# First convolution of a two-layer network: transposes of the strip move into the banks of the logits, V gets a third bank

## The chip, the cores and the metric

The program runs on one core of a Trainium2 chip. The metric is the device time of one execution in microseconds (us); lower is better. The engines go by their short names: PE is TensorE (matrix products and transposes), PEld its weight loads, DVE is VectorE, ACT is ScalarE, POOL is GpSimd, SP is SyncE, which here issues the DMAs. PSUM, the memory that PE writes into, has eight banks of 128 x 512 float32; they are what this change deals out anew.

## What is computed

Two layers, each a convolution-like attention and a mixture of experts, on x of shape (4, 128, 128, 128), all in float32. The change lies in the first convolution alone, which is this, with K = 3, K2 = 9, 4 heads of 32 channels:

```python
x = x + _L0_conv_ref(_ln_c(x), w_qkv, w_v, w_proj)

att = softmax((x @ w_qkv.T).reshape(B, N, HEADS, K2, K2) * scale)   # 324 logits a pixel
v = patches(x)                                                      # 9 neighbours of each pixel
v = jnp.einsum('pij,bnpj->bnpi', w_v, v)
out = jnp.einsum('bhnpq,bhnqd->bhnpd', att, v)
# out is added into the 9 places around each pixel, then projected
return jnp.einsum('bhwc,oc->bhwo', y, w_proj)
```

## The kernel before

The function `conv0_phase` goes over the images in strips of eight rows of pixels, one strip a step, 68 steps (`STEPS0`). The loop body holds four steps (`RING`, written out one after the other on every engine), and the loop turns 17 times. In one step three strips are in work: the strip that comes in is normalised (DVE statistics, ACT `normal`) and transposed (PE `turn_x`, ACT `keep_x`); the strip before it gets its logits (PE `logits`), its softmax (DVE, ACT `exps`) and sends its attention weights to HBM and back (SP, lines 206 to 215) in the layout of bands; the strip before that has its V computed (PE `fill`), copied out of PSUM (ACT `keep_fill`) and multiplied with the bands (DVE `bands`, PE `accumulate`). A finished strip is projected (PE `project`) and added to x (DVE `add_z`).

Each engine runs its own instructions in the order in which they are written, and semaphores hold one engine back for another. So the order of the work is fixed by hand. On PE a step is: for each quarter k of 0 to 3 and each i of 0 to 3, `logits` (only in the first eight of the sixteen), one `fill` (in two places of quarter 1 a second one, 18 in all), `accumulate`; `turn_x(0)` comes between fill 14 and its accumulate, `turn_x(1)` between fill 16 and its accumulate, `project(0)` after accumulate (2, 0), `project(1)` after accumulate (3, 0). On ACT `keep_x(0)` follows `keep_fill` 15, and `keep_x(1)` follows `keep_fill` 17, the last of the step.

The eight banks before: two for `acc` (accumulate), two for `v` (the fills in turn), two for `logit` (the eight rows of logits in turn), one for `turn` (both halves of the transposed strip), one for `z`. What matters of the semaphores:

- `v_kept` counts the copies of V out of PSUM. Fill f waits until fill f - 2 has been copied (line 520 ff.).
- `xT_kept` counts `keep_x`, two a step; it starts at 2. `turn_x(g)` waits for `s * 2 + g + 2`: the second half waits until ACT has copied the first half out of the one bank. `logits(r)` waits for `s * 2 + 1 + r // 4`: rows 0 to 3 for the first half of the strip that came in one step before, rows 4 to 7 for the second.
- `logits_read` counts the rows of logits that DVE has read; a row waits until the row two before it has been read.

A row of logits in the rows below is PE line 510, a fill 528, accumulate 550 and 558, project 577, turn_x 569; keep_fill is ACT line 440, normal 452, keep_x 462; a row of logits read is DVE lines 318 and 319, a band 225. Every float32 matrix product of the program stands twice in the trace, so a fill (16 products) is x32.

Of the kernel before, what the change touches and what calls it, by code (L numbers as in the profile page):

```python
# [8 lines left out]
ACT = mybir.ActivationFunctionType  # L9
AXX = mybir.AxisListType.X  # L10

B, H, W, C = 4, 128, 128, 128
# [10 lines left out]
SROWS = 8  # L23
# [53 lines left out]
def conv0_phase(nc, xp, wqkvT, wvT, wprojT, x1):  # L77
# [7 lines left out]
    with ExitStack() as ctx:  # L85
        ph = Phase(nc, ctx, "c0")
# [7 lines left out]
        ident = sb("ident", [128, 128])  # L94
# [14 lines left out]
        xhat = sb("xhat", [128, SROWS, C])  # L109
# [12 lines left out]
        Y = [sb(f"Y{i}", [128, SROWS + 2, W + 2]) for i in range(2)]  # L122

        acc_ps = ph.banks("acc", 2)
        v_ps = ph.banks("v", 2)
        logit_ps = ph.banks("logit", 2)
        turn_ps, = ph.banks("turn", 1)
        z_ps, = ph.banks("z", 1)

        att_hbm = [nc.dram_tensor(f"att_hbm{i}", [TILES, 4, SROWS, K2 * NPH], F32, kind="Internal").ap() for i in range(2)]  # L130
# [17 lines left out]
        xT_kept = sem("xT_kept")  # L148
        edges_ready = sem("edges_ready")
        logits_made = sem("logits_made")  # L150
        logits_read = sem("logits_read")
# [3 lines left out]
        v_kept = sem("v_kept")  # L155
# [12 lines left out]
        FILLS = [(0, 0), (0, 1), (0, 2), (0, 3), (1, 0), (1, 4), (1, 1), (1, 5), (1, 2), (1, 3),  # L168
                 (2, 0), (2, 1), (2, 2), (2, 3), (3, 0), (3, 1), (3, 2), (3, 3)]
        NF = len(FILLS)  # L170
        DVE_CHAIN = 20

        def fills_before(k):

            return sum(q < k for q, _ in FILLS)
# [243 lines left out]
        @block.scalar  # L419
        def _(act):  # L420
            act.wait_ge(consts_d, 2)
            act.sem_inc(v_kept, 2)
            act.sem_inc(xT_kept, 2)
            with act.Fori(0, STEPS0 // RING, 1) as turn:
                for slot in range(RING):
                    it, u = turn * (RING // 2) + slot // 2, slot % 2
                    s = it * 2 + u

                    def keep_fill(f):

                        k, i = FILLS[f]
                        act.wait_ge(v_made, s * NF + f + 1)
                        if i < 4:
                            act.wait_ge(acc_made, s * 4 + k)
                            half_q, g = divmod(i, 2)
                            dst = V[k % 2][:, g, 4 * half_q:4 * half_q + 4, :]
                        else:
                            act.wait_ge(acc_made, s * 4 + 1)
                            dst = V8[:, 4 * (i - 4):4 * (i - 4) + 4, :]
                        act.activation(dst.rearrange("p j c -> p (j c)"), v_ps[f % 2][:], ACT.Copy).then_inc(v_kept, 1)  # L440

                    def exps(g):

                        act.wait_ge(logits_read, s * SROWS + 4 * g + 4)
                        rows = slice(4 * g, 4 * g + 4)
                        act.activation(expo[:, rows], expo[:, rows], ACT.Exp, scale=float(HD0) ** -0.5).then_inc(exp_ready, 1)

                    def normal(r):

                        act.wait_ge(shift_ready, s + 1)  # L450
                        act.wait_ge(xT_turned, s * 2)
                        last = act.activation(xhat[:, r, :], xin[u][:, r, :], ACT.Identity, bias=shift[:, r:r + 1], scale=rstd[:, r:r + 1])
                        if r % 4 == 3:
                            last.then_inc(xhat_ready, 1)

                    def keep_x(g):

                        act.wait_ge(xT_turned, s * 2 + g + 1)
                        for di in (1, 0, 2):

                            first, end = max(4 * g, di - 1), min(4 * g + 4, SROWS + di - 1)
                            last = act.activation(xT[slot][di][:, 1:W + 1, first + 1 - di:end + 1 - di],  # L462
                                                  turn_ps[:].rearrange("c (w r) -> c w r", r=4)[:, :, first - 4 * g:end - 4 * g], ACT.Copy)
                        last.then_inc(xT_kept, 1)

                    def keep_acc(k):


                        out, at = Y[u if k >= 0 else 1 - u], QCOLS * (k % QUARTERS)
                        first = 2 if at else 0  # L470
                        src = acc_ps[(k + 1) % 2][:, 0:REGION].rearrange("c (r w) -> c r w", w=QCOLS + 2)
                        act.wait_ge(acc_made, s * 4 + k + 2)
                        if k == 0:
                            act.wait_ge(y_ready, s + 1)
                            act.wait_ge(z_made, s * 2)
                        act.activation(out[:, :, at + first:at + QCOLS + 2], src[:, :, first:QCOLS + 2], ACT.Copy).then_inc(acc_copied, 1)

                    for f, (k, i) in enumerate(FILLS):
                        if i == 0:
                            keep_acc(k - 2)  # L480
                        keep_fill(f)
                        if (k, i) == (1, 4):
                            exps(0)
                        if (k, i) == (2, 0):
                            exps(1)
                        if (k, i) in ((2, 1), (2, 2), (2, 3), (3, 0)):
                            r = 2 * ((2, 1), (2, 2), (2, 3), (3, 0)).index((k, i))
                            normal(r)
                            normal(r + 1)
                        if (k, i) in ((3, 1), (3, 3)):  # L490
                            keep_x(i // 2)

        @block.tensor
        def _(pe):
# [3 lines left out]
            with pe.Fori(0, STEPS0 // RING, 1) as turn:  # L498
                for slot in range(RING):
                    it, u = turn * (RING // 2) + slot // 2, slot % 2  # L500
                    s = it * 2 + u
                    old = 1 - u

                    def logits(r):

                        pe.wait_ge(logits_read, s * SROWS + max(r - 1, 0))
                        pe.wait_ge(xT_kept, s * 2 + 1 + r // 4)
                        for g in range(4):
                            rot = (K2 - (6 * r + g) % K2) % K2
                            last = pe.matmul(logit_ps[r % 2][32 * g:32 * g + 32, 0:QK].rearrange("t (q s) -> t q s", s=K2),  # L510
                                             xT[slot - 1][1][:, 1 + g:1 + W:4, r],
                                             wrot[:, :, :, rot:rot + K2].rearrange("c q h s -> c (q h) s"),
                                             start=True, stop=True, tile_position=(0, 32 * g), skip_group_check=True)
                        last.then_inc(logits_made, 1)

                    def fill(f):

                        k, i = FILLS[f]
                        pe.wait_ge(edges_ready, s)
                        pe.wait_ge(v_kept, s * NF + f + 1)  # L520
                        for t in range(4):
                            for p in range(4):
                                if i < 4:
                                    q, j = 4 * (i % 2) + p, QTILES * k + 4 * (i // 2) + t
                                else:
                                    q, j = 8, QTILES * p + 4 * (i - 4) + t
                                di, dj = divmod(q, K)
                                last = pe.matmul(v_ps[f % 2][32 * p:32 * p + 32, C * t:C * t + C],  # L528
                                                 xT[slot - 2][di][:, 4 * j + dj:4 * j + dj + 4, :].rearrange("c w r -> c (w r)"), wv_sb[:, q, :],
                                                 start=True, stop=True, tile_position=(0, 32 * p), skip_group_check=True)  # L530
                        last.then_inc(v_made, 1)

                    def accumulate(k, i):
# [4 lines left out]
                        if i == 0:  # L538
                            pe.wait_ge(acc_kept, s * 4 + k)
                            pe.wait_ge(band_d, (s * 4 + k) * 2 - (1 if k else 0))  # L540
                            pe.wait_ge(v_kept, s * NF + fills_before(k) + 2)
                        if i == 2:
                            pe.wait_ge(band_d, (s * 4 + k) * 2)
                        if (k, i) == (1, 3):
                            pe.wait_ge(band8_ready, s + 1)
                            pe.wait_ge(v_kept, s * NF + 10)
                        for j in (2 * i, 2 * i + 1):
                            for g in range(2):
                                for h in range(HEADS0):
# [14 lines left out]
                    def turn_x(g):  # L564

                        pe.wait_ge(xhat_ready, s * 2 + g + 1)
                        pe.wait_ge(xT_kept, s * 2 + g + 2)
                        for r in range(4):
                            last = pe.transpose(turn_ps[:, r:4 * W:4], xhat[:, 4 * g + r, :], ident[:])
                        last.then_inc(xT_turned, 1)  # L570

                    def project(g):
# [8 lines left out]
                    f = 0  # L581
                    for k in range(QUARTERS):
                        for i in range(4):
# [3 lines left out]
                            f += 1  # L587
                            if f < NF and FILLS[f][1] >= 4:
                                fill(f)
# [1125 lines left out]
```

## Time and profile before

| | us |
|---|---|
| median of 3 runs | 9226.78 |
| lowest and highest of them | 9221.49, 9232.55 |
| the profiled execution, its own time | 9221.83 |
| its span, first to last instruction | 9220.1 |
| of which the first convolution, about | 43 to 3345 |

The profile is one execution. A row of its timeline merges neighbouring instructions of one line and one engine; the number in brackets is the time for which the engine stood idle before, and behind the arrow is who ended that. "issue" stands where the engine waited for nothing that the profile shows. The waits view adds such idle times up. A wait is put down to the semaphore that came last.

### The profile page before, as it was taken

What the parts mean: (1) busy time and instruction counts of PE and PEld (TensorE: products, weight loads), DVE (VectorE), ACT (ScalarE), POOL (GpSimd) and SP (SyncE); (2) the same over time, 40 slices, a digit from 0 to 9 for tenths busy, and PEclk for the clock granted to TensorE, in tenths of its full rate; (3) what the DMA queues carried; (4) which work ended last, traced back from release to release, by engine and by line L of the source; (5) the groups of instructions that cost most, each with busy time, mean ns of one, the idle gap of its engine ahead of it and who ended that gap; (6) DMA issues with size and microseconds to landing.
All of it is one profiled execution on the core that took longest, in us unless ns stands there. A gap on an engine that the chain in (4) does not pass through costs nothing. (4 is left out here: it accounts for less than half of the span.)

```text
span 9220.1 us, 369245 instructions
## 1 busy us (share of the span) xinstructions
PE 7440.9 (81%) x141914; PEld 5663.8 (61%) x141914; DVE 6360.1 (69%) x22166; ACT 4884.0 (53%) x15035; POOL 2844.0 (31%) x2469
## 2 busy tenths in 40 slices
PE   6888888888888866393998979897989899895658
PEld 5667776776677742292666656665666566662248
DVE  8888887888878879802666656665666566668941
ACT  3444444444444433200887868786878688783300
POOL 0000000000000012202665656564656556562211
PEclk9999999999999975555999989998999899995555
DMA  3333333333333332330111111011111111112232
GB/s 79 92 93 89 93 92 92 91 92 91 93 91 87 94 85 80 84 109 17 27 25 34 25 32 30 23 31 26 30 30 30 29 27 25 34 25 69 82 99 65
DMA packets 1115597, 563.39 MB, mean 61 GB/s; under 512 B 455664, under 2 KB 1077812, under 8 KB 1113840
## 3 DMA queue, kind: packets, MB, share of 16 engines
q1 hardware_dynamic: 1109744, 535.27, 22.8%
q8 instruction: 1166, 19.10, 0.9%
q0 software_dynamic: 4096, 4.17, 0.2%
q14 instruction: 591, 4.84, 0.2%
HBM read 375.83 MB, written 162.33 MB: 58 GB/s over the span
## 5 line engine op out<-in xcount | busy, mean ns | idle before, releaser
L1342 POOL TENSOR_TENSOR c_prob<-c_prob,c_inv 128x784 f32<-128x784 f32 x1024 | 1530.3, 1494 | 1487.0 <-DVE c_inv L1457 1487.0
L1539 ACT ACTIVATE c_prob<-c_score,c_low 128x196 f32<-128x196 f32 x4096 | 1815.4, 454 | 88.0 <-DVE c_low L1397 88.0
L528 PE MATMUL c_v_ps<-c_wv,c_xT 128*32 128x128 f32 x39168 | 1432.5, 283 | 163.4 <-issue 162.9
L440 ACT ACTIVATE c_V<-c_v_ps 128x512 f32<-128x512 f32 x1224 | 734.6, 600 | 1563.2 <-PE c_v_ps L528 1561.3
L528 PEld LDWEIGHTS c_v_ps<-c_wv,c_xT 128*32 128x32 f32 x39168 | 1170.0, 114 | 415.3 <-issue 290.3
L225 DVE TENSOR_TENSOR c_band<-c_A,c_mask 128x2016 f32<-128x2016 f32 x612 | 1365.6, 2250 | 0.6 <-DMA c_A<-att_hbm 0.6
L1579 PE MATMUL c_probT_ps<-c_ident,c_prob 128*98 128x128 f32 x8192 | 1137.4, 283 | 0.0
L1579 PEld LDWEIGHTS c_probT_ps<-c_ident,c_prob 128*98 128x98 f32 x8192 | 873.8, 130 | 239.8 <-issue 216.8
L1457 DVE RECIPROCAL c_inv<-c_total 128x4 f32<-128x4 f32 x1024 | 179.6, 175 | 1158.2 <-ACT c_prob L1539 634.3
L1527 ACT ACTIVATE c_probT<-c_probT_ps 98x512 f32<-98x512 f32 x1024 | 613.0, 599 | 582.8 <-PE c_probT_ps L1579 582.8
L1397 DVE CUSTOM_DVE_ANT_0 c_score<-c_score_ps,c_bias_in 128x196 f32<-128x196 f32 x3072 | 906.6, 351 | 0.0
L550 PE MATMUL c_acc_ps<-c_band,c_V 128*32 128x60 f32 x34816 | 750.4, 221 | 106.1 <-issue 94.4
L1539 ACT ACTIVATION_READ_ACCUMULATOR c_prob<-c_score,c_low 128x1 f32 x4096 | 812.0, 198 | 0.0
L257 POOL TENSOR_TENSOR c_xT<-c_xT,c_keep 128x128 f32<-128x128 f32 x68 | 32.4, 477 | 2472.5 <-ACT c_xT L462 2472.5
L550 PEld LDWEIGHTS c_acc_ps<-c_band,c_V 128*32 128x32 f32 x34816 | 653.4, 113 | 165.2 <-issue 145.6
L1568 PE MATMUL c_score_ps<-c_kwin,c_q_pair 32*128 32x196 f32 x8192 | 650.6, 388 | 106.7 <-DVE c_low L1397 91.5
L1475 DVE COPY c_probT<-c_probT_ps 98x512 f32<-98x512 f32 x1024 | 701.1, 685 | 30.9 <-PE c_probT_ps L1579 30.7
L1637 PE MATMUL c_both_ps<-c_probT,c_value 128*32 128x128 f32 x16384 | 667.3, 281 | 1.4 <-ACT c_attT L1553 1.4
L1624 PE MATMUL c_both_ps<-c_wv,c_xwin 128*98 128x128 f32 x4096 | 652.9, 283 | 13.0 <-ACT c_attT L1553 13.0
L1568 PEld LDWEIGHTS c_score_ps<-c_kwin,c_q_pair 32*128 32x128 f32 x8192 | 329.9, 188 | 486.6 <-issue 317.4
L318 DVE TENSOR_REDUCE c_peak<-c_logit_ps 128x36 f32<-128x324 f32 x544 | 267.9, 492 | 466.7 <-PE c_logit_ps L510 460.7
L510 PE MATMUL c_logit_ps<-c_wrot,c_xT 128*32 128x324 f32 x4352 | 478.6, 507 | 103.4 <-issue 60.7
(203 smaller groups left out, 12532.8 us busy)
## 6 DMA issues: line engine op xcount, KB each, us to landing
att_hbm<-c_att SPq DMA_DIRECT2D x136, 648.0 KB
c_A<-att_hbm SPq DMA_DIRECT2D x1088, 72.0 KB, 2.3
c_xs<-x SPq DMA_DIRECT2D x72, 512.0 KB, 4.6
c_xin<-xp SPq DMA_DIRECT2D x69, 512.0 KB, 5.8
c_xres<-xp SPq DMA_DIRECT2D x68, 512.0 KB
x<-c_xout SPq DMA_DIRECT2D x68, 512.0 KB
f_xg<-x SPq DMA_DIRECT2D x68, 512.0 KB, 4.1
f_xg<-out SPq DMA_DIRECT2D x68, 512.0 KB, 4.0
```

The source lines that it names most:

```text
L225: return dve.tensor_tensor(out.rearrange("p j (r s) -> p j r s", s=K2), bcast(src.rearrange("p (j s) -> p j s", s=K2), 2, BAND // K2), bca ...
L440: act.activation(dst.rearrange("p j c -> p (j c)"), v_ps[f % 2][:], ACT.Copy).then_inc(v_kept, 1)
L528: last = pe.matmul(v_ps[f % 2][32 * p:32 * p + 32, C * t:C * t + C], xT[slot - 2][di][:, 4 * j + dj:4 * j + dj + 4, :].rearrange("c w r -> ...
L550: pe.matmul(place_of[32 * h:32 * h + 32, :, 4 * j:4 * j + 6], V[(k - 1) % 2][:, g, j, 32 * h:32 * h + 32], band[(k - 1) % 2][:, j, g, h, 0 ...
L1342: pool.tensor_tensor(prob[m % 4][:], prob[m % 4][:], bcast(inv[m % 4][:], 2, NKEY), ALU.mult).then_inc(prob_ready, 1)
L1397: last = dve.tensor_tensor_reduce(score[i % 2][:, p, :], score_ps[p][:, 0:NKEY], bias_of(i)[:, p].rearrange("q k r -> q (k r)"), 1.0, MASK ...
L1475: dve.tensor_copy(probT[m % 2][0:KHALF, 2:4].rearrange("k p h q -> k (p h q)"), probT_ps[1][0:KHALF, :]).then_inc(probT_kept_d, 1)
L1539: last = act.activation(prob[m % 4][:, p, :], score[m % 2][:, p, :], ACT.Exp, bias=low[m % 4][:, p:p + 1], scale=-1.0, accum_out=total[m % ...
L1568: last = pe.matmul(score_ps[p][:, 0:NKEY], q_pair[u % 2][32 * p:32 * p + 32, bc].rearrange("c h q -> c (h q)"), kwin[u % SLOTS][32 * p:32 ...
L1579: last = pe.transpose(probT_ps[half][0:KHALF, at:at + 128], prob[m % 4][:, p, KHALF * k:KHALF * k + KHALF], ident[:])
L1624: last = pe.matmul(value_ps[0:KHALF, C * k:C * k + C], xwin[v % SLOTS][:, BS * vc + WIN // 2 * k:BS * vc + WIN // 2 * (k + 1), :].rearrang ...
L1637: last = pe.matmul(att_ps[32 * p:32 * p + 32, :], value[m % 2][:, k, 32 * p:32 * p + 32], probT[m % 2][:, p, k, :], start=(k == 0), stop=( ...
```

## The change

V gets three banks in place of two: fill f writes bank f % 3, and waits until fill f - 3 has been copied. For that the bank of the transposes is given up: `turn_x(0)` writes into the first bank of the logits, `turn_x(1)` into the second. Each waits that DVE has read all eight rows of logits of the step (`logits_read`), in place of `xT_kept`. In turn the logits of the next step have to find their bank copied out by ACT: row 0 waits for `keep_x(0)` of the step before, as it did, and row 1 and all later ones for `keep_x(1)`, where rows 1 to 3 waited for `keep_x(0)` before. The starting count of `v_kept` goes from 2 to 3, and the waits against it rise by one with it; they ask for the same copies. No instruction that computes is added or taken out.

```diff
-        v_ps = ph.banks("v", 2)
+        v_ps = ph.banks("v", 3)
         logit_ps = ph.banks("logit", 2)
-        turn_ps, = ph.banks("turn", 1)
+
+        turn_ps = logit_ps
...
-            act.sem_inc(v_kept, 2)
+            act.sem_inc(v_kept, 3)
...
-                        act.activation(dst.rearrange("p j c -> p (j c)"), v_ps[f % 2][:], ACT.Copy).then_inc(v_kept, 1)
+                        act.activation(dst.rearrange("p j c -> p (j c)"), v_ps[f % 3][:], ACT.Copy).then_inc(v_kept, 1)
...
-                                                  turn_ps[:].rearrange("c (w r) -> c w r", r=4)[:, :, first - 4 * g:end - 4 * g], ACT.Copy)
+                                                  turn_ps[g][:].rearrange("c (w r) -> c w r", r=4)[:, :, first - 4 * g:end - 4 * g], ACT.Copy)
...
                     def logits(r):
 
                         pe.wait_ge(logits_read, s * SROWS + max(r - 1, 0))
-                        pe.wait_ge(xT_kept, s * 2 + 1 + r // 4)
+                        pe.wait_ge(xT_kept, s * 2 + (2 if r else 1))
...
-                                last = pe.matmul(v_ps[f % 2][32 * p:32 * p + 32, C * t:C * t + C],
+                                last = pe.matmul(v_ps[f % 3][32 * p:32 * p + 32, C * t:C * t + C],
...
-                            pe.wait_ge(v_kept, s * NF + fills_before(k) + 2)
+                            pe.wait_ge(v_kept, s * NF + fills_before(k) + 3)
...
-                            pe.wait_ge(v_kept, s * NF + 10)
+                            pe.wait_ge(v_kept, s * NF + 11)
...
                     def turn_x(g):
 
                         pe.wait_ge(xhat_ready, s * 2 + g + 1)
-                        pe.wait_ge(xT_kept, s * 2 + g + 2)
+                        pe.wait_ge(logits_read, s * SROWS + SROWS)
                         for r in range(4):
-                            last = pe.transpose(turn_ps[:, r:4 * W:4], xhat[:, 4 * g + r, :], ident[:])
+                            last = pe.transpose(turn_ps[g][:, r:4 * W:4], xhat[:, 4 * g + r, :], ident[:])
```

PE's instructions at `turn_x(1)`, the end of fill 16 to the start of fill 17 of the first step in the loop body, before (a name's digits are its buffer; a wait in brackets holds the instruction until its count is reached):

```order
L528 MATMUL c0_v_ps0<-c0_wv,c0_xT2_1 32x128
L567 REGISTER_ALU [waits c0_xhat_ready]
L569 MATMUL c0_turn_ps0<-c0_ident,c0_xhat 128x128 [waits c0_xT_kept]
L569 MATMUL c0_turn_ps0<-c0_ident,c0_xhat 128x128 x3
L550 MATMUL c0_acc_ps1<-c0_band0,c0_V0 32x10x6 [waits c0_band_d]
L550 MATMUL c0_acc_ps1<-c0_band0,c0_V0 32x10x6 x15
L520 REGISTER_ALU [waits c0_edges_ready]
L528 MATMUL c0_v_ps1<-c0_wv,c0_xT2_1 32x128 [waits c0_v_kept]
```

and after:

```order
L530 MATMUL c0_v_ps1<-c0_wv,c0_xT2_1 32x128
L571 MATMUL c0_logit_ps1<-c0_ident,c0_xhat 128x128 [waits c0_logits_read,c0_xhat_ready]
L571 MATMUL c0_logit_ps1<-c0_ident,c0_xhat 128x128 x3
L552 MATMUL c0_acc_ps1<-c0_band0,c0_V0 32x10x6 [waits c0_band_d]
L552 MATMUL c0_acc_ps1<-c0_band0,c0_V0 32x10x6 x15
L522 REGISTER_ALU [waits c0_edges_ready]
L530 MATMUL c0_v_ps2<-c0_wv,c0_xT2_1 32x128 [waits c0_v_kept]
```

The transposes stand at the same place; they go into the second bank of the logits and wait for DVE's reading instead of ACT's copy. Fill 17 goes into a third bank.

PE's instructions from the first accumulate of the next step to its second row of logits, before:

```order
L539 REGISTER_ALU
L540 REGISTER_ALU [waits c0_acc_kept]
L541 REGISTER_ALU [waits c0_band_d]
L550 MATMUL c0_acc_ps0<-c0_band1,c0_V1 32x10x6 [waits c0_v_kept]
L550 MATMUL c0_acc_ps0<-c0_band1,c0_V1 32x10x6 x15
L510 MATMUL c0_logit_ps1<-c0_wrot,c0_xT0_1 32x324 [waits c0_xT_kept,c0_logits_read]
L510 MATMUL c0_logit_ps1<-c0_wrot,c0_xT0_1 32x324 x3
```

and after:

```order
L541 REGISTER_ALU
L542 REGISTER_ALU [waits c0_acc_kept]
L543 REGISTER_ALU [waits c0_band_d]
L552 MATMUL c0_acc_ps0<-c0_band1,c0_V1 32x10x6 [waits c0_v_kept]
L552 MATMUL c0_acc_ps0<-c0_band1,c0_V1 32x10x6 x15
L509 REGISTER_ALU [waits c0_logits_read]
L512 MATMUL c0_logit_ps1<-c0_wrot,c0_xT0_1 32x324 [waits c0_xT_kept]
L512 MATMUL c0_logit_ps1<-c0_wrot,c0_xT0_1 32x324 x3
```

The names of the waits are the same, and one of them has an instruction of its own now; what it doesn't show is the count: before, `c0_xT_kept` stood for the first half of the strip, now it stands for both.

ACT from `keep_fill` 16 to `keep_x(1)`, before:

```order
L440 ACTIVATE c0_V1<-c0_v_ps0 128x512 [waits c0_acc_made,c0_v_made]
L432 REGISTER_ALU
L440 ACTIVATE c0_V1<-c0_v_ps1 128x512 [waits c0_acc_made,c0_v_made]
L458 REGISTER_ALU
L462 ACTIVATE c0_xT0_1<-c0_turn_ps0 128x128x4 [waits c0_xT_turned]
L462 ACTIVATE c0_xT0_0<-c0_turn_ps0 128x128x3
L462 ACTIVATE c0_xT0_2<-c0_turn_ps0 128x128x4
```

and after:

```order
L442 ACTIVATE c0_V1<-c0_v_ps1 128x512 [waits c0_acc_made,c0_v_made]
L434 REGISTER_ALU
L442 ACTIVATE c0_V1<-c0_v_ps2 128x512 [waits c0_acc_made,c0_v_made]
L460 REGISTER_ALU
L464 ACTIVATE c0_xT0_1<-c0_logit_ps1 128x128x4 [waits c0_xT_turned]
L464 ACTIVATE c0_xT0_0<-c0_logit_ps1 128x128x3
L464 ACTIVATE c0_xT0_2<-c0_logit_ps1 128x128x4
```

Nothing moved on ACT; the copies read other banks.

## Rows read from the trace of the kernel before

**Rows 1.** Stretch, us; busy us (instructions) PE, PEld, DVE, ACT, POOL; PEclk, DMA share, GB/s.
```profile
60.00:3240.00 3180.00, 2628.07 (x93845) 2227.95 (x93834) 2635.74 (x4059) 1375.93 (x2511) 166.06 (x196) 0.95 0.36 91
```

**Rows 2.** Waits in the first convolution: who <- whom, us in total, times, longest.
```profile
DVE c_peak L318 <- PE c_logit_ps L510: 460.7, 178, 10.2
...
PE c_v_ps L528 <- issue: 162.9, 178, 3.2
...
PE c_acc_ps L558 <- issue: 128.4, 122, 3.2
PE c_acc_ps L550 <- issue: 94.4, 96, 3.2
...
PE c_logit_ps L510 <- issue: 60.7, 17, 4.0
...
PE c_turn_ps L569 <- ACT c_xT L462: 58.3, 68, 0.9
PE c_z_ps L577 <- DVE c_xout L341: 51.6, 44, 2.2
...
DVE c_part L326 <- ACT c_expo L446: 38.1, 31, 2.2
...
DVE c_band L225 <- DMA c_A<-att_hbm: 0.6, 2, 0.4
...
PEld c_v_ps L528 <- ACT c_V L440: 0.3, 1, 0.3
```

**Rows 3.** Timeline of PE, one step's end: start, us, instructions, [idle before <- releaser].
```profile
1625.86 1.08 PE L528 MATMUL c_v_ps<-c_wv,c_xT 128*32 128x128 f32 x31 [0.90 <-issue]
1626.87 0.66 PE L569 MATMUL c_turn_ps<-c_ident,c_xhat 128*128 128x128 f32 x4
...
1629.61 1.13 PE L577 MATMUL c_z_ps<-c_wproj,c_Y 128*128 128x128 f32 x8 [1.52 <-DVE c_xout L341]
...
1631.98 1.06 PE L528 MATMUL c_v_ps<-c_wv,c_xT 128*32 128x128 f32 x32
1633.90 0.66 PE L569 MATMUL c_turn_ps<-c_ident,c_xhat 128*128 128x128 f32 x4 [0.86 <-ACT c_xT L462]
...
1635.81 0.60 PE L550 MATMUL c_acc_ps<-c_band,c_V 128*32 128x60 f32 x32
```

**Rows 4.** Timeline of ACT, the same stretch.
```profile
1627.49 0.87 ACT L452 ACTIVATE c_xhat<-c_xin,c_shift,c_rstd 128x128 f32<-128x128 f32 x2
...
1632.31 1.54 ACT L462 ACTIVATE c_xT<-c_turn_ps 128x512 f32<-128x512 f32 x3
...
1636.06 0.60 ACT L440 ACTIVATE c_V<-c_v_ps 128x512 f32<-128x512 f32 x1 [1.72 <-PE c_v_ps L528]
1636.55 1.59 ACT L462 ACTIVATE c_xT<-c_turn_ps 128x512 f32<-128x512 f32 x3
```

**Rows 5.** Timeline of PE, the start of the step after.
```profile
1637.31 0.83 PE L510 MATMUL c_logit_ps<-c_wrot,c_xT 128*32 128x324 f32 x8
...
1638.84 0.74 PE L550 MATMUL c_acc_ps<-c_band,c_V 128*32 128x60 f32 x29
1639.37 0.47 PE L510 MATMUL c_logit_ps<-c_wrot,c_xT 128*32 128x324 f32 x1
...
1643.17 0.71 PE L528 MATMUL c_v_ps<-c_wv,c_xT 128*32 128x128 f32 x17 [0.59 <-issue]
...
1646.80 1.02 PE L558 MATMUL c_acc_ps<-c_band,c_V 32*32 32x60 f32 x58 [0.38 <-issue]
```

**Rows 6.** Timeline of DVE, the same step.
```profile
1638.31 0.49 DVE L318 TENSOR_REDUCE c_peak<-c_logit_ps 128x36 f32<-128x324 f32 x1 [3.82 <-PE c_logit_ps L510]
...
1650.33 2.26 DVE L225 TENSOR_TENSOR c_band<-c_A,c_mask 128x2016 f32<-128x2016 f32 x1 [0.19 <-DMA c_A<-att_hbm]
```

**Rows 7.** DMA queues from 60 to 3240 us: packets, MB, share of 16 engines.
```profile
q8 instruction: 769, 12.60, 1.7%
```

More of the change, by code:

```diff
@@ L170, in conv0_phase @@
         NF = len(FILLS)
+        assert NF % 3 == 0
         DVE_CHAIN = 20
```

## The prediction

> **What bounds the kernel now.** I read the first convolution alone, since the change lies there. The table of stretches comes first: in 3180 us of it PE is busy 2628 us and DVE 2636 us, 83% each, ACT 1376 us [rows 1]. No engine is full, so the time is set by a chain that passes from one to another, and the view of the waits tells by whom. DVE waits 460.7 us for rows of logits, that is for PE. PE waits for DVE 51.6 us (the projection, which needs its bank emptied by `add_z`) and for ACT 58.3 us, 68 times, once a step: that is the second `turn_x` waiting for `keep_x(0)`. The rest of PE's idle time, 162.9 + 128.4 + 94.4 + 60.7 = 446 us, is "issue", waiting for nothing that the profile shows [rows 2].
>
> What "issue" is, the timeline tells. PE breaks off in the middle of a group of like instructions, 0.59 us at 1643.17 and again 0.38 us at 1646.80 [rows 5], with 127 products issued between the two rows. In the stretch of 3180 us the queue named "instruction" brings 769 packets, 12.60 MB, so 16 KB each [rows 7]; PE issues 93,845 + 93,834 instructions there [rows 1], 244 a packet, or 122 products with their weight loads. The breaks come as often as a packet is used up: PE waits for its own program. A block of 127 products takes 3.63 us from break to break, and that is the pace of PE wherever it isn't held by another engine.
>
> So the chain of a step is PE (paced by its program) to DVE to PE at the projection, then PE alone through `turn_x(1)` to the first logits of the next step. There DVE stands idle, 3.82 us in the step shown [rows 6], and starts when PE's logits come.
>
> **The change part by part.** *The wait of `turn_x(1)`.* It goes from ACT's copy of the first half to DVE's reading of logits row 7, and to the normalised rows. In the step shown these rows are made by 1627.49 + 0.87 = 1628.4 [rows 4], and fill 16 ends at 1631.98 + 1.06 = 1633.0 [rows 3]; the last bands of quarter 1, for which accumulate (2, 2) has already waited, follow row 7 in DVE's order. Neither holds PE. How much goes: the first `turn_x` of the step starts at 1626.87, 0.07 us before the modelled end of its fill (1625.86 + 1.08); the second starts at 1633.90, 0.86 us after the end of its own [rows 3]. So 0.86 to 0.93 us a step, 58 to 63 us over 68 steps.
>
> *What of it the program's own pace takes back.* This is the open size. Counting the products from the break at 1625.86 (31, 4, 32, 8, 32 and 20 of the next 32 make the first 127), two blocks of 127 end inside the accumulates that start at 1631.56 and 1635.81, at about 1631.85 and 1636.0, and no break stands at either place: PE had been held by other engines, 1.52 us at the projection and 0.86 us at `turn_x(1)`, and its program had come meanwhile [rows 3]. The second block takes 4.15 us now, and 3.22 to 3.29 without the wait. If no block can be shorter than 3.63 us, only 0.52 us a step goes, 35 us. But the third block, from 1636.0, ends inside the accumulate that starts at 1638.84, with no break, after some 2.9 us [rows 5]: behind a wait the next packet is already under way, and blocks are shorter than 3.63 us. Since the projection's wait of 1.52 us still stands in the block ahead, I take this second case, nearest in place, and the 58 us that PE was seen idle. The bounds are 0 and 63.
>
> The Trainium skill, "Runtime: NRT & Kernel Launch", section Instruction fetch mechanics, says that instructions come in 16 KiB blocks and that crossing a block's end is mostly hidden. The trace agrees on the size and not on the hiding, with 446 us of "issue" [rows 2]; by the page the whole 63 us would go, which lies within the case that I forecast.
>
> *What is late next.* After `turn_x(1)` all of PE moves forward by some 0.9 us: its accumulates, fill 17, the first logits. DVE has 3.82 us of idle time there and moves with it [rows 6]. ACT's last copy of V waits 1.72 us for fill 17 [rows 4], so ACT moves with PE too. What doesn't move is the trip of the attention weights through HBM, which started from DVE's `norms(1)` ahead of `turn_x(1)`. The ninth band, the last to need it, waited 0.19 us in the step shown [rows 6], though only 0.6 us in two of all steps [rows 2]. How much room the other steps have is in no row. With none at all, DVE loses 0.93 us there in every step; it has a later wait in 31 steps (`norms` for ACT's exponentials, 38.1 us, so 1.23 each [rows 2]) that covers this, and the other 37 would cost 34 us. Two waits in 68 speak for mostly enough room; I take 3 us.
>
> *The wait of logits row 1.* It now asks for `keep_x(1)`, and behind it on PE stand that row, fill 1 and the accumulates, and on DVE the row's maximum. In the step shown `keep_x(1)` ends at 1636.55 + 1.59 = 1638.14 [rows 4] and row 1 starts at 1639.37 [rows 5]: 1.23 us of room. Both hang on fill 17, since ACT is idle 1.72 us before its copy, and would still be for 0.8 us when that comes 0.93 us sooner. The room stays; cost zero.
>
> *The third bank of V.* The fills wait 0.3 us in all for a copy [rows 2], so there is nothing to win, and the bank costs nothing. The accumulates' waits ask for the same copies as before. Instructions are neither added nor taken out, only waits sit on other instructions here and there; zero, give or take 5 us.
>
> **The sum.** 58 less 3 is 55 us. From the profiled execution's 9221.8 us this gives 9166.8; the median of the runs is 5 us above that execution, so 9226.8 - 55 = 9172 us.
>
> **The rivals.** *The program's pace takes it back.* For it: 446 us of "issue", six breaks or so a step, and the block in question would fall below 3.63 us. Against it: the block of 2.9 us right behind. It gives 35 us at the floor of 3.63, 9192 us, and in the worst case, where PE only waits for its program instead of for ACT, 9227 us.
>
> *The weights from HBM become the bound.* For it: the wait of 0.19 us; against it: only two waits in 68 steps. With no room anywhere 58 - 34 = 24 us remain, 9203 us. It needs a landing that on average falls within 0.9 us of its use.
>
> *Logits row 1 waits for `keep_x(1)`, and the kernel gets slower.* It decides once ACT is late by more than 1.23 us, and it is slower than before once it is late by more than 1.23 + 0.93 = 2.16 us a step. If ACT ran a further 2.7 us late, the time from the end of `keep_x(0)` to the start of `keep_x(1)` (1636.55 less 1633.85 [rows 4]), it would cost (2.70 - 2.16) x 68 = 37 us, 9264 us. Against it: ACT is idle 1.72 us just there, and 57% of the stretch [rows 1].
>
> *It does nothing,* as when another wait ends last at `turn_x(1)`. Of the two that stand there ACT's ends 4.6 us before fill 16 does (1628.4 to 1633.0), and DVE's lies ahead of an accumulate of quarter 2, so this is little.
>
> **How the numbers follow.** The forecast, 40 to 75 us less: 0.70. Partly taken back, by the program's pace or by the weights, 18 to 40 us less: 0.12. Taken back whole, or nothing changed, within 18 us: 0.12, of which the program's pace has most. Slower through row 1 or another way: 0.06. About 0.2%, 18 us, is what a measurement of this kernel can tell from no change. So faster 0.82, same 0.12, slower 0.06. The range goes down to 9152 us, 63 us of the wait and 12 more for what DVE and the program may give on top, and up to 9208 us, which takes in the floor of 3.63 us and the weights without room; it leaves out the two last cases.
>
> **What would show it.** The row of PE's transposes waiting for ACT, 58.3 us, is gone, and no row of the logits waiting for ACT's copies takes its place. The second `turn_x` of a step starts within 0.1 us of its fill's end. The first row of logits comes some 0.9 us sooner after `turn_x(0)`. The sum of PE's "issue" stays near 446 us; if it rises by tens of us, the program's pace took the gain, and if "DVE c_band waits for DMA" rises from 0.6 us, the weights did. The forecast is wrong if the time of the first convolution falls by less than 40 us although the wait is gone.

## The result, and the profile after

| | before | changed |
|---|---|---|
| median of 6 runs, us | 9225.94 | 9171.56 |
| lowest, highest | 9221.49, 9232.55 | 9162.45, 9193.46 |
| profiled execution, us | 9221.83 | 9168.93 |

The ratio is 0.9945, with a 95% interval of 0.9932 to 0.9958: 54 us or 0.6% less, and clear of no change.

All of it lies in the first convolution. The copies of the transposes run to the end of it, and their last start moved from 3340.3 to 3286.2 us, 54.1 us sooner (the rows of that line, before and changed; the first start stands still). The whole execution lost 52.9 us.

```profile
L462 ACT ACTIVATE c_xT<-c_turn_ps x408: 495/592/777, 84.4 to 3340.3; 128x512 f32<-128x512 f32 x136
```

```profile
L464 ACT ACTIVATE c_xT<-c_logit_ps x408: 490/592/772, 84.2 to 3286.2; 128x512 f32<-128x512 f32 x136
```

The waits of the changed kernel in the first convolution, which answer to [rows 2]:

```profile
DVE c_peak L320 <- PE c_logit_ps L512: 395.2, 167, 8.8
...
PE c_v_ps L530 <- issue: 178.0, 184, 2.9
...
PE c_acc_ps L560 <- issue: 126.3, 132, 2.6
PE c_acc_ps L552 <- issue: 101.5, 110, 3.3
...
PE c_logit_ps L512 <- issue: 64.7, 20, 4.3
...
PE c_z_ps L579 <- DVE c_xout L343: 44.8, 43, 2.1
...
DVE c_band L227 <- DMA c_A<-att_hbm: 6.9, 7, 1.2
...
PE c_acc_ps L552 <- DVE c_band L227: 3.5, 6, 1.2
...
PEld c_v_ps L530 <- ACT c_V L442: 0.3, 1, 0.3
```

and one row of the same view of the kernel before, which is not among the rows above:

```profile
PE c_acc_ps L550 <- DVE c_band L225: 8.9, 14, 1.1
```

The row of PE's transposes waiting for ACT, 58.3 us, is gone, and no row of transposes or of logits waiting for ACT's copies takes its place. But "issue" is up: 178.0 + 126.3 + 101.5 + 64.7 = 470.5 us, where it was 446. PE's waits for DVE are down, at the projection from 51.6 to 44.8 us and at the bands from 8.9 to 3.5. DVE's waiting for logits fell from 460.7 to 395.2 us, so DVE moved with PE. The ninth band's waiting for its loads rose from 0.6 to 6.9 us.

That "issue" is PE's program can be seen in the trace of the changed kernel. Each of the 446 breaks that make up the 470.5 us ends 1.1 to 2.0 us (median 1.4) behind the end of a packet of the queue named "instruction". A break, where there is one, also stands at the same product in every turn of the loop, 124 to 127 products from the next such place. One kind differs: 16 of these waits, 62.8 us in all (60.4 before the change), stand ahead of the first logits of the loop's body, one each time the loop goes back to its start, 3.9 us each.

The stretch of the table [rows 1], 50 us shorter for nearly the same number of instructions:

```profile
60.00:3190.00 3130.00, 2619.41 (x93876) 2221.83 (x93868) 2636.24 (x4057) 1375.51 (x2510) 166.12 (x196) 0.96 0.37 93
```

PE's timeline at the same step, which answers to [rows 3, 5]:

```profile
1611.77 1.08 PE L530 MATMUL c_v_ps<-c_wv,c_xT 128*32 128x128 f32 x31 [1.17 <-issue]
1612.78 0.66 PE L571 MATMUL c_logit_ps<-c_ident,c_xhat 128*128 128x128 f32 x4
...
1613.92 1.16 PE L579 MATMUL c_z_ps<-c_wproj,c_Y 128*128 128x128 f32 x8
...
1616.33 1.06 PE L530 MATMUL c_v_ps<-c_wv,c_xT 128*32 128x128 f32 x32
1617.32 0.66 PE L571 MATMUL c_logit_ps<-c_ident,c_xhat 128*128 128x128 f32 x4
...
1620.73 0.82 PE L512 MATMUL c_logit_ps<-c_wrot,c_xT 128*32 128x324 f32 x8
...
1622.25 0.27 PE L552 MATMUL c_acc_ps<-c_band,c_V 128*32 128x60 f32 x2
1622.95 0.57 PE L552 MATMUL c_acc_ps<-c_band,c_V 128*32 128x60 f32 x27 [0.44 <-issue]
1623.31 0.47 PE L512 MATMUL c_logit_ps<-c_wrot,c_xT 128*32 128x324 f32 x1
```

Fill 16 ends at 1616.33 + 1.06 = 1617.39, and the second `turn_x` starts at 1617.32, 0.07 us ahead of that, just as the first one does behind its own fill (1612.78 against 1611.77 + 1.08). From 1611.77 two blocks of 127 products end inside the accumulates that follow fills 15 and 17, without a break. The third used to end without one after some 2.9 us; now PE breaks off for 0.44 us at 1622.95 just there. (In this step the projection's wait of 1.52 us is gone too, so one step alone doesn't tell which of the two brought the break.) This is what the program's pace takes back. The step shown is one of 17 at the same place in the loop's body: a break stood there in 5 of them before, 1.9 us in all, and stands there in 16 of them now, 8.7 us. Over all steps the breaks within 240 products behind the second `turn_x` grew from 88.7 to 106.8 us, 18 of the 24 us by which "issue" rose.

ACT and DVE, which answer to [rows 4, 6]:

```profile
1619.47 0.60 ACT L442 ACTIVATE c_V<-c_v_ps 128x512 f32<-128x512 f32 x1 [0.77 <-PE c_v_ps L530]
1619.96 1.62 ACT L464 ACTIVATE c_xT<-c_logit_ps 128x512 f32<-128x512 f32 x3
```

```profile
1621.72 0.49 DVE L320 TENSOR_REDUCE c_peak<-c_logit_ps 128x36 f32<-128x324 f32 x1 [2.98 <-PE c_logit_ps L512]
```

ACT's idle time before the last copy of V went from 1.72 to 0.77 us, so ACT moved with PE. `keep_x(1)` ends at 1619.96 + 1.62 = 1621.58, and the second row of logits starts at 1623.31: the new wait has 1.7 us of room. DVE still stands idle for 2.98 us before the first row.

### The profile page after: what moved, and what is told of

It reads as the page before. It is cut to its first block and busy times, and to the rows that moved or that the text cites. A ratio compares the mean times of both kernels' runs of the same rounds, so it can differ in the third digit from the quotient of the medians.

```text
span 9167.2 us, 369245 instructions
## 1 busy us (share of the span) xinstructions
PE 7439.5 (81%) x141914; PEld 5664.6 (62%) x141914; DVE 6360.3 (69%) x22166; ACT 4884.3 (53%) x15035; POOL 2844.0 (31%) x2469
## 5 line engine op out<-in xcount | busy, mean ns | idle before, releaser
L1541 ACT ACTIVATE c_prob<-c_score,c_low 128x196 f32<-128x196 f32 x4096 | 1814.9, 454 | 86.8 <-DVE c_low L1399 86.8
L530 PE MATMUL c_v_ps<-c_wv,c_xT 128*32 128x128 f32 x39168 | 1432.7, 283 | 178.8 <-issue 178.0
L552 PE MATMUL c_acc_ps<-c_band,c_V 128*32 128x60 f32 x34816 | 749.3, 220 | 107.6 <-issue 101.5
L512 PE MATMUL c_logit_ps<-c_wrot,c_xT 128*32 128x324 f32 x4352 | 473.3, 502 | 107.6 <-issue 64.7
L1626 PEld LDWEIGHTS c_both_ps<-c_wv,c_xwin 128*98 128x98 f32 x4096 | 510.7, 170 | 65.2 <-issue 19.7
```

Source lines behind the costliest of these rows:

```text
L530: last = pe.matmul(v_ps[f % 3][32 * p:32 * p + 32, C * t:C * t + C], xT[slot - 2][di][:, 4 * j + dj:4 * j + dj + 4, :].rearrange("c w r -> ...
L552: pe.matmul(place_of[32 * h:32 * h + 32, :, 4 * j:4 * j + 6], V[(k - 1) % 2][:, g, j, 32 * h:32 * h + 32], band[(k - 1) % 2][:, j, g, h, 0 ...
L1541: last = act.activation(prob[m % 4][:, p, :], score[m % 2][:, p, :], ACT.Exp, bias=low[m % 4][:, p:p + 1], scale=-1.0, accum_out=total[m % ...
L1626: last = pe.matmul(value_ps[0:KHALF, C * k:C * k + C], xwin[v % SLOTS][:, BS * vc + WIN // 2 * k:BS * vc + WIN // 2 * (k + 1), :].rearrang ...
```

## The experiments

Theory 1: the gain is the wait of the second `turn_x`, and PE alone sets the time there. Theory 2: the third bank of V has a share in it. Theory 3: PE goes at the pace at which its program arrives, and that takes back a part of what is won. Theory 4: the weights' way through HBM takes a part.

### The two halves of the change apart

The transposes through the logits' banks, V with two banks (on the changed kernel):

```diff
-        v_ps = ph.banks("v", 3)
+        v_ps = ph.banks("v", 2)
...
-            act.sem_inc(v_kept, 3)
+            act.sem_inc(v_kept, 2)
...
-                                last = pe.matmul(v_ps[f % 3][32 * p:32 * p + 32, C * t:C * t + C],
+                                last = pe.matmul(v_ps[f % 2][32 * p:32 * p + 32, C * t:C * t + C],
```

> One part of the change alone: the transposes go through the banks of the logits, V stays at two banks (one bank of PSUM is left unused). Theory 1 (the whole gain is the wait of the second turn_x for ACT's copy): no wait of a fill for a copy of V to be seen, time like the changed kernel's, 9171 us give or take 10. Theory 2 (the third bank of V gives part of the gain, since PE now comes sooner to fill 17 while ACT is still copying): fills wait for ACT, up to 0.6 us a step, 9171 to 9212 us.

Measured: 9161.75 us, ratio 0.9931 (0.9918 to 0.9944).

```profile
PE c_z_ps L579 <- DVE c_xout L343: 46.2, 48, 2.2
...
PEld c_v_ps L530 <- ACT c_V L442: 0.6, 2, 0.3
```

The ratio lies just below the interval of the whole change, 0.9932 to 0.9958, and the two intervals overlap: this part alone gives the whole gain, as far as can be measured. Fills wait 0.6 us for ACT in all, not up to 0.6 us a step. "Issue" is at 175.9 + 125.1 + 104.1 + 64.1 = 469.2 us, as in the changed kernel, and the break behind the second `turn_x` stands in 15 of the 17 steps like the one shown.

The third bank of V alone:

```diff
-        turn_ps = logit_ps
+        turn_ps = [logit_ps[1], logit_ps[1]]
...
                         pe.wait_ge(logits_read, s * SROWS + SROWS)
+                        pe.wait_ge(xT_kept, s * 2 + g + 2)
```

> The other part alone: V has three banks, both transposes of a step go through the second bank of the logits, and the second one waits for ACT's copy of the first, as before the change. Theory 1 (the gain is that wait): the row of the transposes waiting for ACT stands at 58 us again, and the time is that of the kernel before, 9226 us give or take 10. Theory 2 (the third bank gives part of the gain): 5 to 50 us less than before.

Measured: 9223.44 us, ratio 1.0001 (0.9991 to 1.0010).

```profile
PE c_logit_ps L572 <- ACT c_xT L464: 57.3, 68, 0.9
```

The wait is back with 57.3 us, and so is the time. "Issue" is back too, at 166.8 + 135.6 + 87.2 + 61.4 = 451.0 us, and the break stands in 3 of the 17 steps. So it is the loss of this wait that brings the break and the rise of "issue". Theory 2 finds no support in either run: the third bank of V wins nothing that can be measured, some 9 us either way by this interval, and the gain is that of the second place for the transposes.

### A longer wait in the kernel before

```diff
                         pe.wait_ge(xT_kept, s * 2 + g + 2)
+                        if g:
+                            pe.wait_ge(v_kept, s * NF + 19)
```

> The kernel before, with its wait made longer: the second turn_x of a step waits also until ACT has copied fill 16, which in the profile of before ends 0.44 us after turn_x starts (1633.71 + 0.63 against 1633.90 us). Theory 1 (PE alone sets the time from the projection to the next step's logits, so a wait there counts in full): 0.44 to 0.5 us more a step, 30 to 34 us more in all, 9256 to 9260 us. Theory 3 (the program's pace covers part of a wait there: while PE stands, its program arrives): only a part of it, 9230 to 9250 us, and the sum of PE's issue time falls below 446 us by about the missing part.

Measured: 9262.50 us, ratio 1.0042 (1.0028 to 1.0055), 39 us more.

```profile
PE c_v_ps L528 <- issue: 157.5, 163, 3.0
PE c_acc_ps L558 <- issue: 143.1, 134, 3.6
...
PE c_turn_ps L571 <- ACT c_V L440: 90.0, 68, 1.4
PE c_acc_ps L550 <- issue: 89.2, 97, 3.2
...
PE c_logit_ps L510 <- issue: 60.8, 16, 4.1
```

The wait grew by 90.0 - 58.3 = 31.7 us, the time by 26 to 51 us by the interval, and the last copy of the transposes starts 37.6 us later (3340.3 to 3377.9). "Issue" is at 450.6 us, 4 us up and not down. In this direction a wait at this place counts in full, as theory 1 has it; no part of it is seen to be covered.

### Half of each fill's columns left out

```diff
-                                last = pe.matmul(v_ps[f % 3][32 * p:32 * p + 32, C * t:C * t + C],
+                                last = pe.matmul(v_ps[f % 3][32 * p:32 * p + 32, C * t:C * t + C // 2],
-                                                 xT[slot - 2][di][:, 4 * j + dj:4 * j + dj + 4, :].rearrange("c w r -> c (w r)"), wv_sb[:, q, :],
+                                                 xT[slot - 2][di][:, 4 * j + dj:4 * j + dj + 4, :].rearrange("c w r -> c (w r)"), wv_sb[:, q, 0:C // 2],
```

The banks of V are also set to zero once, at the start of the program.

> The changed kernel, with half the columns of every product of the fills left out (64 in place of 128; the other half of V is what stood in the bank), so each fill takes 0.44 us of PE in place of 0.88 and the number of instructions stays. Theory 3 (outside the stretches where it is held by another engine PE goes at the pace of its program, some 3.6 us for 127 products): PE is less busy by several us a step, its issue time rises by about as much, and the time falls by under 100 us. Its rival (PE's own work sets the pace, and the issue time is something apart): 18 x 0.44 x 68 = 540 us less, about 8630 us, with DVE's waiting for logits nearly gone.

Measured: 9161.43 us, ratio 0.9933 (0.9909 to 0.9957).

Its busy times in the same stretch as the changed kernel's, its waits, and three breaks of its timeline:

```profile
60.00:3190.00 3130.00, 2308.04 (x93721) 1902.65 (x93710) 2628.53 (x4056) 1362.09 (x2506) 169.03 (x195) 0.88 0.37 93
```

```profile
PE c_v_ps L530 <- issue: 337.6, 232, 4.2
...
PE c_acc_ps L552 <- issue: 198.9, 163, 4.9
PE c_acc_ps L560 <- issue: 178.2, 140, 2.0
...
PE c_logit_ps L512 <- issue: 68.4, 20, 4.3
```

```profile
1601.25 0.59 PE L530 MATMUL c_v_ps<-c_wv,c_xT 128*32 128x64 f32 x27 [0.39 <-issue]
...
1604.76 0.59 PE L530 MATMUL c_v_ps<-c_wv,c_xT 128*32 128x64 f32 x27 [1.57 <-issue]
...
1608.10 1.08 PE L530 MATMUL c_v_ps<-c_wv,c_xT 128*32 128x64 f32 x31 [1.05 <-issue]
```

In this stretch PE is busy 2308 us where it was 2619, 311 us less; over the whole first convolution it is 321 us less (2720 to 2399). "Issue" there is 337.6 + 198.9 + 178.2 + 68.4 = 783 us where it was 470.5, 313 us more. Nearly all that was left out of the work went into waiting for the program, and the time stayed that of the changed kernel. The breaks stand 3.51 and 3.34 us apart, little less than the 3.63 us of full fills. Over the whole trace, where two breaks are a block apart with no other wait between them, half of the pairs lie more than 4.0 us apart, with half fills and with full ones alike. The granted clock fell from 0.96 to 0.88 in the stretch, and a part of the products ran longer: the projection at 1611.11 took 2.08 us, the one shown of the changed kernel 1.16. That doesn't touch the reading, since PE waited more, not less. Theory 3 holds as to what sets PE's pace.

### The loads of the ninth band early

```diff
+                        for m in range(QUARTERS if k == 0 else 0):
+                            ms = slice(QTILES * m, QTILES * m + QTILES)
+                            sp.dma_start(A8[old][32 * m:32 * m + 32],
+                                         att_hbm[old][ms, :, :, 8 * NPH:9 * NPH].rearrange("j g r x -> (g r) j x")).then_inc(A8_loaded[old], 16)
-                        sp.dma_start(A8[old][32 * k:32 * k + 32],
-                                     att_hbm[old][js, :, :, 8 * NPH:9 * NPH].rearrange("j g r x -> (g r) j x")).then_inc(A8_loaded[old], 16)
```

> The changed kernel, with SP's four loads for the ninth band issued right behind the four loads of the first quarter, where before each of them came behind the loads of its own quarter. In the changed kernel the band's waiting for these loads rose from 0.6 to 6.9 us in all. Theory 4 (the weights from HBM have become a part of the chain): that row goes back to nearly 0 and the time falls by 5 to 10 us, to 9162 to 9166 us. Theory 1 (DVE has later waits that cover it): the row goes to nearly 0 and the time stays, 9171 us give or take 10.

Measured: 9175.04 us, ratio 0.9948 (0.9935 to 0.9961). The row of the band waiting for its loads is gone from the waits view, and nothing was won that can be measured. The 5 to 10 us of theory 4 lie within the noise of two such ratios, so the times don't exclude it. The traces speak for theory 1: DVE now waits 404.0 us for logits where it was 395.2, and the last copy of the transposes starts 1.4 us later, not sooner.

### The second projection one accumulate later

```diff
-                            if (k, i) in ((2, 0), (3, 0)):
+                            if (k, i) in ((2, 0), (3, 1)):
                                 project(k - 2)
```

> The changed kernel, with the second projection of a step one accumulate later, behind fill 15 and accumulate (3, 1), so that PE does 1.3 us of other work while DVE finishes the add that frees its bank. PE waits 44.8 us for this in the changed kernel. Theory 3 (the program's pace: in the changed kernel the block behind the projection's wait already takes 3.1 to 3.3 us with nothing but that wait ahead of it to bring its packet in time): the wait goes, PE's issue time rises from 470 us by 20 to 40 us, and the time falls by 5 to 25 us, to 9146 to 9166 us. Theory 1 alone (every wait that is removed there counts in full, as the one of the second turn_x did): 40 to 45 us less, 9126 to 9131 us, and the issue time stays.

Measured: 9128.96 us, ratio 0.9888 (0.9874 to 0.9903).

```profile
PE c_v_ps L530 <- issue: 176.5, 208, 2.9
...
PE c_acc_ps L560 <- issue: 133.2, 136, 3.0
PE c_acc_ps L552 <- issue: 111.2, 117, 3.5
...
PE c_logit_ps L512 <- issue: 61.9, 18, 4.2
...
DVE c_band L227 <- DMA c_A<-att_hbm: 14.2, 15, 1.7
...
DVE c_xout L343 <- PE c_z_ps L579: 0.9, 3, 0.4
```

PE's wait for DVE at the projection is gone, and DVE waits 0.9 us for it in turn. "Issue" rose by 12 us, to 482.8, less than the 20 to 40 that theory 3 gave. The medians fell by 43 us, the ratios (0.9945 to 0.9888) give 53, and the spans of the two profiled executions, 9167.2 and 9135.6 us, 32, which is what the rows give: 44.8 - 12.3. All three lie above the 5 to 25 us of theory 3, and theory 1 is nearer: of 44.8 us about a quarter came back as "issue". The working left out that the projection's own 1.16 us of PE time moved with it into the block that would have been too short; that this is why is argued, not shown.

Both edits together, the same two pieces:

```diff
-                            if (k, i) in ((2, 0), (3, 0)):
+                            if (k, i) in ((2, 0), (3, 1)):
...
+                        for m in range(QUARTERS if k == 0 else 0):
```

> The changed kernel with both: the second projection one accumulate later, and the loads for the ninth band early. Theory 3 expects 5 to 25 us less than the changed kernel, as without the loads. Theory 4 expects that DVE, which now sets more of the time, gains by the early loads, 10 us more than with the projection alone.

Measured: 9125.23 us, ratio 0.9889 (0.9874 to 0.9904), the same as with the projection alone, although the band's 14.2 us of waiting for loads are gone here. This doesn't decide on theory 4: the two ratios don't exclude its 10 us, and in the two profiled executions the last copy of the transposes does start 15.8 us sooner with the early loads (3254.8 to 3239.0). One execution of each is not enough to tell, and it stays open here. Either of these two kernels is faster than both kernels of the study, by 1.1% against before.

### Half of the ninth band's products left out

```diff
-                        for j in range(QTILES):
+                        for j in range(1, QTILES, 2):
```

> The changed kernel with every second product of the ninth band left out (line 560; 128 of PE's 1432 products a step, one block of its program; the ninth neighbour's share of the result is halved). These products keep PE busy for 0.97 us a group of 64, so 1.9 us a step. Theory 3 (program's pace): a whole block of 3.6 us a step goes, less what lies behind other engines' waits, 200 to 245 us less than the changed kernel, about 8950 us, with the issue time falling by some 100 us. Its rival (PE's own work): 1.9 x 68 = 132 us less, about 9040 us, with the issue time unchanged.

Measured: 9065.31 us, ratio 0.9826 (0.9809 to 0.9843), 106 us less than the changed kernel.

```profile
DVE c_peak L320 <- PE c_logit_ps L512: 332.2, 102, 9.7
...
PE c_v_ps L530 <- issue: 145.9, 138, 3.5
...
PE c_z_ps L579 <- DVE c_xout L343: 122.1, 67, 2.2
...
PE c_acc_ps L552 <- issue: 86.8, 109, 3.4
...
PE c_logit_ps L512 <- issue: 67.1, 32, 4.0
...
PE c_acc_ps L560 <- issue: 60.0, 69, 1.7
PE c_acc_ps L552 <- DVE c_band L227: 44.1, 49, 1.9
```

Neither forecast of the time came true. On PE's side theory 3 holds in the main: "issue" is 145.9 + 86.8 + 67.1 + 60.0 = 359.8 us, 111 less, while PE is busy 112 us less over the first convolution (2720 to 2608), not the 132 us that were expected. Together that is 223 us or 3.3 us a step, twice the work that was left out. But PE's waits for DVE rose by 77 us at the projection (44.8 to 122.1) and by 41 us at the bands (3.5 to 44.1). These 118 us taken off leave 105; the time fell by 106. With a block less on PE, DVE sets the time of more of the step.

## Why the prediction was right, and where it missed

The forecast was 9172 us; measured were 9171.56, well inside 9152 to 9208. The mechanism was the one forecast: the wait went, and its length is most of the gain. That the sum met the time within a microsecond is luck: it put at nothing 24 us that the program's pace took, and some 20 us that came back elsewhere.

1. *The wait of `turn_x(1)`, 58 to 63 us.* Right. The row is gone. In all 68 steps the second transposes now start 0.07 us ahead of their fill's end, where they started 0.86 us behind it on average, so it is the 63 us that went. The first logits come 10.4 us behind the first `turn_x` where they came 11.2 us behind it, on average, near the 0.9 us that were forecast. The longer wait, counted in full, and the two halves run apart confirm that this is all of the change that matters, as far as can be measured.
2. *What the program's pace takes back, put at nothing of the 58 us.* This term was too small, and the sentence that "issue" stays near 446 us was wrong: it rose by 24 us. The step that failed is the reading of the block of 2.9 us as spare room. That block ended without a break because PE had stood at `turn_x(1)` just before. With the wait gone it breaks off at its end, 0.44 us in the step shown, in 16 of the 17 steps like it and in 15 with the transposes' part alone, against 5 before and 3 with the wait put back. The floor of 3.63 us, the other bound, was wrong too: in the step shown the block with the transposes in it now goes without a break, in some 3.2 us. Nor is 3.63 us the pace of PE wherever nothing else holds it. In the trace of before, half of the breaks a block apart with no other wait between them lie more than 4.2 us apart, and 20 to 24 us behind the second `turn_x` they lie 5.6 us apart on average. And the 60 us at the loop's returns, which the prediction added to the rest of "issue", are no breaks between two blocks that follow each other.
3. *The weights from HBM, 3 us.* The wait rose as said, from 0.6 to 6.9 us, but no cost of it can be measured: with the loads early it goes, the time stays, and DVE waits for logits instead.
4. *Not in the sum:* PE's waits for DVE fell by 6.8 us at the projection and 5.4 us at the bands. Together the rows of idle time give 58.3 - 24 + 12 = 46 us. PE is also busy 8.5 us less over the first convolution (2728.6 to 2720.1), 0.07 x 68 = 5 us of it by the transposes' start ahead of their fill's end; why the rest, isn't shown. That makes the 54 us by which the last copies moved.
5. *Logits row 1 and `keep_x(1)`, zero.* Right: no such row, and 1.7 us of room in the step shown. The rival that ended slower had nothing to show.
6. *The third bank of V, zero.* Right within the noise, some 9 us, by the run of it alone.

The Trainium skill, "Runtime: NRT & Kernel Launch", section Instruction fetch mechanics, which the prediction weighed, has blocks of 16 KiB, and calls the cost of crossing a block's end mostly hidden. This trace agrees on the blocks, with 12.60 MB in 769 packets, and not on the hiding: "issue" holds 470.5 us of the changed kernel's first convolution, some 408 of them away from the loop's returns, and it took up nearly all the work that was left out of the fills.

## What to carry to other kernels

Where PE breaks off in the middle of like instructions at a regular count, count the instructions, not the columns: leaving out half of the columns of the fills saved nothing, and leaving out a block of instructions took twice their work off PE's time. A block that ends without a break just behind a wait need not be spare room. In such a kernel a wait still counted for most of its length when it went; look at the next break behind it for what is given back. A buffer is worth adding only where a wait names it; the bank that the change names first had 0.3 us of waits to win.

## What the runs showed that was not expected

With half of the fills' columns PE was 321 us less busy and waited 313 us longer for its program, so the exchange was nearly one to one. The 44.8 us at the projection, a wait that the prediction had left standing, turned out to be worth 32 us by the profiles, 43 by the medians and 53 by the ratios, by moving one call. And some 63 us of "issue" are no breaks in the middle of the work but the 16 returns of the loop, 3.9 us each; no run here tried fewer of them.
